# Inverse square root of every norm: one power on GpSimd in place of six small VectorE operations

## The chip, the cores and the metric

One Trainium2 chip, all 8 cores of it, each with two of the 16 sequences and no exchange between cores. The time is the device time of one execution in microseconds, that of the slowest core, as the median of several executions.

## What is computed

Four gated layers over x of 16 x 64 x 512, in float32, each an attention (or mixing) part and a feed-forward part, with a layer norm without weights ahead of each part:

```python
def _layernorm(x, axis=-1, eps=1e-05):
    m = jnp.mean(x, axis=axis, keepdims=True)
    v = jnp.var(x, axis=axis, keepdims=True)
    return (x - m) / jnp.sqrt(v + eps)

x = x + tanh(g_xattn[0]) * xattn0(_layernorm(x), ctx)      # 32 heads of 128, 8 key heads
x = x + tanh(g_ffn[0])   * ffn0(_layernorm(x))             # weights and activations rounded to 8 bits' range
x = x + tanh(g_xattn[1]) * xattn1(_layernorm(x), ctx, pos, mask)   # rotary, masked
x = x + tanh(g_ffn[1])   * ffn1(_layernorm(x))             # base weight plus experts of rank 64, routed by the mean
x = x + tanh(g_xattn[2]) * xattn2(_layernorm(x), ctx)      # keys and values of context and latents
x = x + tanh(g_ffn[2])   * ffn2(_layernorm(x))             # base weight plus two of eight experts of rank 16
x = x + tanh(g_xattn[3]) * xattn3(_layernorm(x), ctx)      # correlation over positions by Fourier matrices
x = x + tanh(g_ffn[3])   * ffn3(_layernorm(x))             # SwiGLU of width 1376
```

So there are eight norms: two to a layer, one row of 512 values to a token.

## The kernel before, in words

A core holds its 2 x 64 = 128 tokens as the 128 partitions of x_sb, 512 columns. Weights stream from HBM in 65 tiles of up to 128 x 2048 values through seven raw buffers; each is split in two halves into a high part, by ScalarE (HI steps, printed as line 1021), and a low part, by VectorE (LO steps, line 1220), and TensorE makes each product in three passes of high and low parts. A raw buffer is loaded anew once VectorE's LO step of its last tile is done; the loads are issued by SyncE.

The order of the work is written out by hand: strings of step names (START, HEAD, BODY, TAIL, FEED0 to FEED3, MIX) are joined to one list of steps, in which `hi` and `lo` place the next split. Every engine walks through the same list and runs the steps for which it has a handler, in that order, so the list fixes each engine's queue. Steps wait for each other by counts of one semaphore for each engine; `signals()` says which events a step gives on which engine, and `at(engine, step, event)` is the count to wait for. WARM steps are products that nobody reads, placed where TensorE would stand idle.

A norm is a step LN:a0 to LN:a3 (ahead of the attention part) or LN:f0 to LN:f3 (ahead of the feed-forward part); the text calls them a layer's first and second norm. VectorE's handler `norm` does all of it. Two values for each token, mean and variance, come from bn_stats and bn_aggr (lines 1236, 1237). Then seven operations on one column make the inverse square root `root`: half variance (1239), a guess from the bits of the number (1240), and five operations (1242 to 1246) that refine it. Each waits for the one before. Then:
- LN:a0, LN:a2 and LN:f0 are not centred ahead: z = (x - mean) * root is made behind the root (line 1249, into zn, for LN:f0 into zb), and TURN, the transposition of zn on TensorE into bank t (line 657), waits for it.
- the other five (the dictionary CENTRED) make zn = 512 x - row sum first (line 1235), so that TURN can go ahead, and put the root into something smaller: into the rotary table of the queries for LN:a1 (cossin_q, line 1252), into the gate and the averaging matrix same1 for LN:f1 (1257, 1260), into the gate for LN:f2 (1257), into the forward Fourier matrix for LN:a3 (fo3, 1254), into two columns for the tanh and the gate of LN:f3 (1263, 1264).

Behind TURN, ScalarE writes the high part of zT from bank t in two halves and VectorE the low part (line 1269, step "lo" of TURN). VectorE's queue holds LN, then TURN's low part.

GpSimd has few steps, in the order of the list: SCALE (probabilities times inverse sums, line 1606), KROPE and QROPE (the rotary sum, line 1590), QUANT0 (one product into q0t, line 1611, waits for zb of LN:f0), BLANK (two memsets, line 1583, once DOWN0 is done; in the list behind LN:a1), BIAS2 (the bias of layer 2's feed-forward part times its gate, line 1616, which waits for inputs loaded early; then x plus that bias, line 1619, which waits for the statistics of LN:f2; in the list behind LN:f2 and the step ROUTE2) and NORM3 (line 1627).

The first steps of the feed-forward part of layer 2 and of layer 1:

```python
FEED2 = """CONTEXT3:0 OUT:2 LN:f2 WARM:v:3:25 TURN:f2 CONTEXT3:1 ROUTE2 hi lo BIAS2 BASE2 HTURN2 BASE2LO ADD2 hi CONTEXT3:2
FEED1 = """OUT:1 LN:f1 lo WARM:v:11:3 TURN:f1 lo MEAN1 LORA1 hi lo ROUTE1 SCORE1 COEF1 hi hi lo BASE1 hi HTURN1 BASE1LO lo lo hi
```

Of the kernel before, what the change touches and what calls it, by code (L numbers as in the profile page):

```python
# [24 lines left out]
FAR = -3.0e38  # L25
MAGIC = 1.5 * 2.0 ** 23
QMAX, LIMIT, EPS = 127.0, 10.0, 1e-5
ROOT_SCALE = 1.5 ** (1 / 5)
GUESS_SCALE = ROOT_SCALE ** (1 / 3)
ROOT_GUESS = 519895977.0  # L30
I0, I3 = 256, 1376
EXPERTS, RANK, RANK1, ROUTER = 8, 16, 64, 128
GATE3 = 256
# [38 lines left out]
def signals(step):  # L72
# [6 lines left out]
    if kind == "LO":  # L79
        return dict(dve=["lo"])  # L80
    if kind == "LN":
        root = ["half", "guess", "a", "y", "t", "q", "r"]
        return dict(dve=["z", "stats", "moments"] + root + CENTRED[step[1]] if step[1] in CENTRED else ["stats", "moments"] + root + ["z"])
    if kind == "TURN":
        return dict(pe=["turned"], act=["hi0", "hi1"], dve=["lo"])
    if kind == "SPREAD":
# [322 lines left out]
def build(nc, dram, y):  # L409
# [15 lines left out]
    def at(who, step, event):  # L425

        return events[who, step, event]

    with ExitStack() as ctx:
        def sb(name, cols, dt=F32, stack=ctx):  # L430
            return stack.enter_context(nc.sbuf_tensor(name, [P, cols], dt))
# [12 lines left out]
        zT, ctxT = sb("zT", 2 * KC * P, F32R), sb("ctxT", 2 * KC * P, F32R)  # L444
        hid = sb("hid", 2 * KC * BC * 2 * S, F32R)
        ident, gates, tg = sb("ident_sb", P), sb("gates_sb", 16), sb("tanh_gates", 8)
        ln, lni, minus_magic = sb("ln", 18), sb("lni", 2, I32), sb("minus_magic", 1)
        bias, ssum, sinv = (sb(n, 2 * G) for n in ("bias", "ssum", "sinv"))
        raw = [sb("raw%d" % i, TILE) for i in range(RAW_SLOTS)]
        split = [sb("split%d" % i, 2 * TILE, F32R) for i in range(SPLIT_SLOTS)]  # L450
# [752 lines left out]
        def _(dve):  # L1203
# [23 lines left out]
            def norm(step):  # L1227
                tag = step[1]
                if tag == ("a", 0):
                    dve.wait_ge(loaded["x"], 16)  # L1230
                else:
                    dve.wait_ge(dve_done, at("dve", X_FROM[tag], "x"))
                if tag in CENTRED:

                    dve.tensor_scalar(zn[:, :], x[:, :], float(D), row_sum, ALU.mult, ALU.subtract).then_inc(dve_done, one(step, "z"))
                then(step, "stats", dve.bn_stats(ln[:, 0:6], x[:, :]))
                then(step, "moments", dve.bn_aggr(ln[:, 6:8], ln[:, 0:6]))
                square = float(D) ** 2 if tag in CENTRED else 1.0
                then(step, "half", dve.tensor_scalar(ln[:, 8:9], ln[:, 7:8], EPS, -0.5 * square, ALU.add, ALU.mult))
                then(step, "guess", dve.tensor_scalar(lni[:, 0:1], ln[:, 8:9].bitcast(I32), -0.5, ROOT_GUESS, ALU.mult, ALU.add))  # L1240
                guess, half_var, y = lni[:, 0:1].bitcast(F32), ln[:, 8:9], ln[:, 11:12]
                then(step, "a", dve.scalar_tensor_tensor(ln[:, 10:11], guess, half_var, guess, ALU.mult, ALU.mult))
                then(step, "y", dve.scalar_tensor_tensor(y, ln[:, 10:11], 1.5 * GUESS_SCALE ** 2, guess, ALU.add, ALU.mult))
                then(step, "t", dve.scalar_tensor_tensor(ln[:, 13:14], y, half_var, y, ALU.mult, ALU.mult))
                then(step, "q", dve.scalar_tensor_tensor(ln[:, 14:15], ln[:, 13:14], 5.0 / 3.0 * ROOT_SCALE ** 2, ln[:, 13:14], ALU.add, ALU.mult))
                then(step, "r", dve.scalar_tensor_tensor(root, ln[:, 14:15], 1.25 * ROOT_SCALE ** 4, y, ALU.add, ALU.mult))
                if tag not in CENTRED:
                    dst = zb if tag == ("f", 0) else zn
                    then(step, "z", dve.tensor_scalar(dst[:, :], x[:, :], ln[:, 6:7], root, ALU.subtract, ALU.mult))
                if tag == ("a", 1):  # L1250
                    dve.wait_ge(dve_done, at("dve", ("ROPE",), "table"))
                    dve.tensor_scalar(cossin_q[:, :], cossin[:, :], root, None, ALU.mult).then_inc(dve_done, one(step, "table"))
                if tag == ("a", 3):
                    dve.tensor_scalar(fo3[:, :], four[:, 0:P], root, None, ALU.mult).then_inc(dve_done, one(step, "matrix"))
                if tag in (("f", 1), ("f", 2)):
                    dve.wait_ge(act_done, at("act", ("GATES",), "gates"))
                    dve.tensor_tensor(scaled_gate, root, tg[:, 4 + tag[1]:5 + tag[1]], ALU.mult).then_inc(dve_done, one(step, "gate"))
                if tag == ("f", 1):
                    dve.wait_ge(loaded["route1"], 16)
                    dve.tensor_scalar(same1[:, :], route1[:, KC * ROUTER + EXPERTS:KC * ROUTER + EXPERTS + P], root, None, ALU.mult  # L1260
                                      ).then_inc(dve_done, one(step, "same"))
                if tag == ("f", 3):
                    dve.tensor_scalar(half_root, root, 0.5, None, ALU.mult).then_inc(dve_done, one(step, "tanh"))
                    then(step, "gated", dve.scalar_tensor_tensor(half_square, root, 0.5, root, ALU.mult, ALU.mult))
# [311 lines left out]
        def _(pool):  # L1576
# [50 lines left out]
                pool.tensor_tensor(per_channel, per_channel, sm3[:, 16 + h * n:16 + (h + 1) * n].unsqueeze(2).broadcast_to([P, n, S]), ALU.mult  # L1627
                                   ).then_inc(pool_done, one(step, "w"))

            run("pool", dict(NORM3=norm3, BLANK=blank, KROPE=keys_rope, QROPE=queries_rope, SCALE=scale_probs, QUANT0=quant0, BIAS2=bias2_add))  # L1630


def constants():
# [137 lines left out]
```

## Time and profile before

| | |
|---|---|
| runs | 327.57, 328.92, 329.12 us; median 328.92 |
| profiled execution | 327.73 us, span 325.7 us (core 2, the slowest of 8; the others 322.8 to 325.4) |
| TensorE busy | 298.2 us (92%) |
| VectorE busy | 256.7 us (79%) |
| ScalarE busy | 206.9 us (64%) |
| GpSimd busy | 43.8 us (13%), 39 instructions |
| read from HBM | 67.47 MB, mean 208 GB/s |

The span runs from a core's first instruction to its last; the time of the execution is some 2 us longer. PE is TensorE's products, PEld its loading of weights, DVE VectorE, ACT ScalarE, POOL GpSimd, SP SyncE. A row of the timeline has the start, the length, the engine, the line of the program, the operation, what it writes and reads, and in brackets how long the engine stood idle before it and what it waited for. The ends of TensorE's products are modelled, and times of GpSimd are rough.

### The profile page before, as it was taken

The page shows a single profiled execution, that of the slowest core. Times are in us where ns is not written, and L with a number is a line of the kernel's source. Part 1 is how long each engine was busy: PE and PEld are TensorE (multiplying, and loading weights), DVE is VectorE, ACT ScalarE, POOL GpSimd, SP SyncE. Part 2 cuts the span into 40 slices and gives each one's busy share as a digit, 9 for nine tenths or more (in the row PEclk, how much of TensorE's full clock was granted, in tenths as well). Part 3 has the DMA queues.
Part 4 walks back from the last instruction along what each step waited for, and adds up shares of the span by engine and source line. Part 5 has one row for each costly group of instructions (what it writes and reads, how often), then busy time and mean ns, then how long its engine had stood idle before and what let it go on. Part 6 is the DMA issues. An engine that isn't in the chain of part 4 may idle for free.

```text
span 325.7 us, 4764 instructions; the slowest of 8 cores (322.8 to 325.7 us)
## 1 busy us (share of the span) xinstructions
PE 298.2 (92%) x1630; PEld 249.7 (77%) x1630; DVE 256.7 (79%) x458; ACT 206.9 (64%) x435; POOL 43.8 (13%) x39
## 2 busy tenths in 40 slices
PE   5898999999999796999999988999989998998995
PEld 5677888878888684877888877779988766886883
DVE  3588758988799979989999767775688566989992
ACT  1869678689964446555988983253789553842670
POOL 0000111111200124143333300000012310000000
PEclk9999999999999986999999999999999997999999
DMA  6999999997569934659988545374455740330000
GB/s 189 316 338 334 339 336 351 336 328 276 192 235 273 302 137 162 185 202 284 332 279 296 192 146 193 129 248 164 174 170 217 258 180 0 132 98 0 2 0 32
DMA packets 11111, 68.04 MB, mean 209 GB/s; under 512 B 1360, under 2 KB 1744, under 8 KB 4048
## 3 DMA queue, kind: packets, MB, share of 16 engines
q1 hardware_dynamic: 11088, 67.74, 61.8%
q8 instruction: 13, 0.21, 0.3%
q14 instruction: 10, 0.08, 0.1%
HBM read 67.47 MB, written 0.26 MB: 208 GB/s over the span
## 4 chain that ended last, share of the span: by engine, by line
PE 51%; DVE 21%; ACT 12%; issue 6%; DMA 6%; POOL 2%; SPq 2%; ACTq 0%; POOLq 0%; DVEq 0%
PE bank_o L626 17%; PE bank_q L626 11%; DVE split L1220 8%; DMA raw<-in_weights 6%; PE bank_q L608 4%; ACT prob L1090 4%; PE bank_s L626 3%; ACT split L1021 3%; PE bank_v L782 3%; PE bank_s L761 3%; DVE bias L1344 2%; PE bank_p L770 2%; ACT OT L1021 1%; POOL qn L1590 1%; DVE x_sb L1214 1%
## 5 line engine op out<-in xcount | busy, mean ns | idle before, releaser
L1220 DVE TENSOR_TENSOR split<-raw,split 128x1024 fp32r<-128x1024 f32 (+2 forms) x130 | 149.9, 1183 | 16.7 <-ACT split L1021 16.4
L1021 ACT ACTIVATE split<-raw 128x1024 fp32r<-128x1024 f32 (+2 forms) x130 | 124.1, 1001 | 17.3 <-PE bank_o L626 7.8
L626 PE MATMUL bank_o<-split,OT 128*128 128x512 f32 (+1 forms) x240 | 60.9, 403 | 0.8 <-ACT OT L1021 0.8
L626 PE MATMUL bank_q<-split,zT 128*128 128x512 f32 (+1 forms) x240 | 59.7, 397 | 1.3 <-ACT KT L1021 1.3
L626 PEld LDWEIGHTS bank_q<-split,zT 128*128 128x128 f32 x240 | 44.3, 188 | 10.3 <-ACT KT L1021 1.7
L626 PEld LDWEIGHTS bank_o<-split,OT 128*128 128x128 f32 (+1 forms) x240 | 44.0, 189 | 10.7 <-issue 1.2
L1606 POOL TENSOR_TENSOR prob<-prob,sinv 128x512 f32<-128x512 f32 (+1 forms) x20 | 18.3, 914 | 171.5 <-DVE sinv L1353 171.5
L1090 ACT ACTIVATE prob<-bank_s,bias 128x128 f32<-128x128 f32 (+1 forms) x80 | 26.6, 346 | 21.1 <-DVE bias L1344 20.9
L1590 POOL TENSOR_TENSOR qn<-rotary 128x512 f32<-128x512 f32 x9 | 19.2, 2135 | 27.8 <-DVE rotary L1307 26.3
L782 PE MATMUL bank_v<-PT,V 128*128 128x256 f32 (+1 forms) x80 | 20.7, 381 | 1.4 <-DVE OT L1360 1.4
L608 PE MATMUL bank_q<-split,zT 128*128 128x512 f32 (+2 forms) x72 | 18.3, 398 | 2.7 <-ACT zT L1021 1.4
L761 PE MATMUL bank_s<-KT,QT 128*128 128x128 f32 (+2 forms) x160 | 20.7, 272 | 0.0
L1360 DVE TENSOR_TENSOR OT<-bank_v,OT 128x512 fp32r<-128x512 f32 (+1 forms) x20 | 13.7, 687 | 7.8 <-ACT OT L1021 7.8
L761 PEld LDWEIGHTS bank_s<-KT,QT 128*128 128x128 f32 (+1 forms) x160 | 19.7, 192 | 0.2
L608 PEld LDWEIGHTS bank_q<-split,zT 128*128 128x128 f32 x72 | 13.2, 203 | 7.4 <-ACT zT L1021 3.1
L1090 ACT ACTIVATION_READ_ACCUMULATOR prob<-bank_s,bias 128x1 f32 x80 | 16.4, 205 | 0.0
L782 PEld LDWEIGHTS bank_v<-PT,V 128*128 128x128 f32 (+1 forms) x80 | 13.7, 184 | 3.6 <-ACT PT L1021 1.3
L1021 ACT ACTIVATE zT<-bank_t 128x256 fp32r<-128x256 f32 x12 | 3.9, 380 | 18.8 <-PE bank_t L657 18.8
L1021 ACT ACTIVATE OT<-bank_v 128x512 fp32r<-128x512 f32 (+1 forms) x20 | 12.0, 602 | 5.4 <-PE bank_v L782 5.4
L770 PE MATMUL bank_p<-ident_sb,prob 128*128 128x128 f32 x80 | 12.3, 277 | 2.5 <-POOL prob L1606 2.5
L770 PEld LDWEIGHTS bank_p<-ident_sb,prob 128*128 128x128 f32 x80 | 9.5, 142 | 6.5 <-POOL prob L1606 5.0
L645 PEld LDWEIGHTS bank_v<-ident_sb 128*128 128x128 f32 x112 | 13.2, 192 | 1.1 <-issue 1.0
(221 smaller groups left out, 403.4 us busy)
## 6 DMA issues: line engine op xcount, KB each, us to landing
raw<-in_weights SPq DMA_DIRECT2D x54, 1024.0 KB, 7.9
raw<-in_weights SPq DMA_DIRECT2D x7, 768.0 KB, 4.5
inv<-in_ffn SPq DMA_DIRECT2D x1, 1152.0 KB, 23.3
four<-in_fourier SPq DMA_DIRECT2D x1, 832.0 KB, 8.7
rope_sb<-in_rope SPq DMA_DIRECT2D x1, 512.0 KB, 19.9
raw<-in_weights SPq DMA_DIRECT2D x1, 512.0 KB, 4.6
raw<-in_weights SPq DMA_DIRECT2D x1, 384.0 KB, 3.3
route_sb<-in_route SPq DMA_DIRECT2D x1, 324.0 KB, 8.5
```

What stands on the lines that cost most here:

```text
L608: mm = pe.matmul(out, rows[k][a], columns[k][b], start=a == b == k == 0, stop=a == 1 and k == n - 1)
L626: mm = pe.matmul(out, lhs[i][a], rhs[i][b], start=first and i == a == b == 0, stop=last and i == len(lhs) - 1 and (a, b) == passes[2][:2])
L645: pe.matmul(bank[name][:, 0:P], ident[:, :], ident[:, :], start=True, stop=True)
L761: mm = pe.matmul(bank[o][:, t * n:(t + 1) * n], QT[g % 2][0:hd, t * P:(t + 1) * P], KT[0:hd, k0:k0 + n], start=lay != 1, stop=lay != 1 or ...
L770: mm = pe.transpose(bank["p"][:, t * P:(t + 1) * P], prob[g % 2][:, t * P:(t + 1) * P], ident[:, :])
L782: mm = pe.matmul(bank["v"][0:hd, b * n:(b + 1) * n], V[:, v0:v0 + hd], PT[:, b * n:(b + 1) * n], start=True, stop=True)
L1021: act.activation(dst, src, ACT.Copy, **scaled).then_inc(act_done, one(step, event))
L1090: ins = act.activation(dst, bank["s%d" % (g % 2)][:, t * n:(t + 1) * n], ACT.Exp, bias=bias[:, c:c + 1], scale=-1.0, accum_out=ssum[:, c:c ...
L1220: dve.tensor_tensor(w[:, 1, half(i, h)], raw[i % RAW_SLOTS][:, half(i, h)], f(w[:, 0, half(i, h)]), ALU.subtract).then_inc(dve_done, one(s ...
L1360: dve.tensor_tensor(lo, bank["v"][0:hd, :].rearrange("p (b g q) -> p b g q", b=BC, g=G), f(hi), ALU.subtract).then_inc(dve_done, one(step, ...
L1590: pool.tensor_tensor(dst[:, :], turned[0][:, :], turned[1][:, :], ALU.add).then_inc(pool_done, one(step, "out"))
L1606: pool.tensor_tensor(pr, pr, inv, ALU.mult).then_inc(pool_done, one(step, "p"))
```

## The change

The constants of the old root go. The seven operations on one column become one on VectorE, variance plus eps (times 512 squared for the centred norms), and one power on GpSimd with the exponent -0.5 from a column lnp that is set once, ahead of the first norm. VectorE waits for it in the handler of the norm. GpSimd gets a handler for LN, so that the power stands in its queue where LN stands in the list.

```diff
--- before.py
+++ after.py
@@ -25,9 +25,6 @@
 FAR = -3.0e38
 MAGIC = 1.5 * 2.0 ** 23
 QMAX, LIMIT, EPS = 127.0, 10.0, 1e-5
-ROOT_SCALE = 1.5 ** (1 / 5)
-GUESS_SCALE = ROOT_SCALE ** (1 / 3)
-ROOT_GUESS = 519895977.0
 I0, I3 = 256, 1376
 EXPERTS, RANK, RANK1, ROUTER = 8, 16, 64, 128
 GATE3 = 256
@@ -79,8 +76,8 @@
     if kind == "LO":
         return dict(dve=["lo"])
     if kind == "LN":
-        root = ["half", "guess", "a", "y", "t", "q", "r"]
-        return dict(dve=["z", "stats", "moments"] + root + CENTRED[step[1]] if step[1] in CENTRED else ["stats", "moments"] + root + ["z"])
+        first = ["power"] if step[1] == ("a", 0) else []
+        return dict(pool=["root"], dve=first + (["z", "stats", "moments", "var"] + CENTRED[step[1]] if step[1] in CENTRED else ["stats", "moments", "var", "z"]))
     if kind == "TURN":
         return dict(pe=["turned"], act=["hi0", "hi1"], dve=["lo"])
     if kind == "SPREAD":
@@ -444,7 +441,7 @@
         zT, ctxT = sb("zT", 2 * KC * P, F32R), sb("ctxT", 2 * KC * P, F32R)
         hid = sb("hid", 2 * KC * BC * 2 * S, F32R)
         ident, gates, tg = sb("ident_sb", P), sb("gates_sb", 16), sb("tanh_gates", 8)
-        ln, lni, minus_magic = sb("ln", 18), sb("lni", 2, I32), sb("minus_magic", 1)
+        ln, lnp, minus_magic = sb("ln", 18), sb("lnp", 1), sb("minus_magic", 1)
         bias, ssum, sinv = (sb(n, 2 * G) for n in ("bias", "ssum", "sinv"))
         raw = [sb("raw%d" % i, TILE) for i in range(RAW_SLOTS)]
         split = [sb("split%d" % i, 2 * TILE, F32R) for i in range(SPLIT_SLOTS)]
@@ -1227,6 +1224,7 @@
             def norm(step):
                 tag = step[1]
                 if tag == ("a", 0):
+                    dve.memset(lnp[:, :], -0.5).then_inc(dve_done, one(step, "power"))
                     dve.wait_ge(loaded["x"], 16)
                 else:
                     dve.wait_ge(dve_done, at("dve", X_FROM[tag], "x"))
@@ -1236,14 +1234,8 @@
                 then(step, "stats", dve.bn_stats(ln[:, 0:6], x[:, :]))
                 then(step, "moments", dve.bn_aggr(ln[:, 6:8], ln[:, 0:6]))
                 square = float(D) ** 2 if tag in CENTRED else 1.0
-                then(step, "half", dve.tensor_scalar(ln[:, 8:9], ln[:, 7:8], EPS, -0.5 * square, ALU.add, ALU.mult))
-                then(step, "guess", dve.tensor_scalar(lni[:, 0:1], ln[:, 8:9].bitcast(I32), -0.5, ROOT_GUESS, ALU.mult, ALU.add))
-                guess, half_var, y = lni[:, 0:1].bitcast(F32), ln[:, 8:9], ln[:, 11:12]
-                then(step, "a", dve.scalar_tensor_tensor(ln[:, 10:11], guess, half_var, guess, ALU.mult, ALU.mult))
-                then(step, "y", dve.scalar_tensor_tensor(y, ln[:, 10:11], 1.5 * GUESS_SCALE ** 2, guess, ALU.add, ALU.mult))
-                then(step, "t", dve.scalar_tensor_tensor(ln[:, 13:14], y, half_var, y, ALU.mult, ALU.mult))
-                then(step, "q", dve.scalar_tensor_tensor(ln[:, 14:15], ln[:, 13:14], 5.0 / 3.0 * ROOT_SCALE ** 2, ln[:, 13:14], ALU.add, ALU.mult))
-                then(step, "r", dve.scalar_tensor_tensor(root, ln[:, 14:15], 1.25 * ROOT_SCALE ** 4, y, ALU.add, ALU.mult))
+                dve.tensor_scalar(ln[:, 8:9], ln[:, 7:8], EPS, square, ALU.add, ALU.mult).then_inc(dve_done, one(step, "var"))
+                dve.wait_ge(pool_done, at("pool", step, "root"))
                 if tag not in CENTRED:
                     dst = zb if tag == ("f", 0) else zn
                     then(step, "z", dve.tensor_scalar(dst[:, :], x[:, :], ln[:, 6:7], root, ALU.subtract, ALU.mult))
@@ -1627,7 +1619,12 @@
                 pool.tensor_tensor(per_channel, per_channel, sm3[:, 16 + h * n:16 + (h + 1) * n].unsqueeze(2).broadcast_to([P, n, S]), ALU.mult
                                    ).then_inc(pool_done, one(step, "w"))
 
-            run("pool", dict(NORM3=norm3, BLANK=blank, KROPE=keys_rope, QROPE=queries_rope, SCALE=scale_probs, QUANT0=quant0, BIAS2=bias2_add))
+            def norm(step):
+
+                pool.wait_ge(dve_done, at("dve", step, "var"))
+                pool.tensor_tensor(ln[:, 12:13], ln[:, 8:9], lnp[:, :], ALU.pow).then_inc(pool_done, one(step, "root"))
+
+            run("pool", dict(LN=norm, NORM3=norm3, BLANK=blank, KROPE=keys_rope, QROPE=queries_rope, SCALE=scale_probs, QUANT0=quant0, BIAS2=bias2_add))
 
 
 def constants():
```

## Rows read from the trace of the kernel before

**Rows 1.** Page, part 2: granted clock and DMA share in 40 slices of 8.1 us.

```profile
PEclk9999999999999986999999999999999997999999
DMA  6999999997569934659988545374455740330000
```

**Rows 2.** Spans and granted TensorE clock of two cores.

```profile
core 2: 325.7 us, clock 0.978
core 3: 323.3 us, clock 0.994
```

**Rows 3.** Timeline at layer 2's first norm: start us, us, instruction [idle before <-releaser].

```profile
217.71 0.15 DVE L1239 TENSOR_SCALAR ln<-ln 128x1 f32<-128x1 f32 x1
...
218.98 0.16 DVE L1246 SCALAR_TENSOR_TENSOR ln<-ln 128x1 f32<-128x1 f32 x1
219.17 0.55 DVE L1249 TENSOR_SCALAR zn<-x_sb,ln 128x512 f32<-128x512 f32 x1
...
219.78 0.66 PE L657 MATMUL bank_t<-ident_sb,zn 128*128 128x128 f32 x4 [0.72 <-DVE zn L1249]
```

**Rows 4.** Timeline at layer 0's second norm.

```profile
105.31 0.55 DVE L1249 TENSOR_SCALAR zb<-x_sb,ln 128x512 bf16<-128x512 f32 x1
...
106.00 1.19 POOL L1611 TENSOR_TENSOR q0t<-zb,inv 128x512 f32<-128x512 bf16 x1 [15.63 <-DVE zb L1249]
106.55 1.73 DVE L1220 TENSOR_TENSOR split<-raw,split 128x1024 fp32r<-128x1024 f32 x1 [0.69 <-ACT split L1021]
```

**Rows 5.** Timeline of GpSimd alone.

```profile
36.42 1.04 POOL L1606 TENSOR_TENSOR prob<-prob,sinv 128x512 f32<-128x512 f32 x1 [36.00 <-DVE sinv L1353]
...
113.97 2.12 POOL L1590 TENSOR_TENSOR qn<-rotary 128x512 f32<-128x512 f32 x1 [6.78 <-DVE rotary L1307]
...
141.18 0.62 POOL L1606 TENSOR_TENSOR prob<-prob,sinv 128x256 f32<-128x256 f32 x1 [2.14 <-DVE sinv L1353]
...
256.14 1.57 POOL L1616 TENSOR_SCALAR bias_sb<-bias_sb,tanh_gates 128x512 f32<-128x512 f32 x1
```

**Rows 6.** Chain that ended last: start us, us, what.

```profile
37.52 0.66 PE bank_p L770 x4
```

**Rows 7.** Page, part 5: busy us and mean ns of one, idle before.

```profile
L1220 DVE TENSOR_TENSOR split<-raw,split 128x1024 fp32r<-128x1024 f32 (+2 forms) x130 | 149.9, 1183 | 16.7 <-ACT split L1021 16.4
```

**Rows 8.** Timeline at layer 1's first norm.

```profile
124.78 0.93 DVE L1235 TENSOR_SCALAR zn<-x_sb,ln 128x512 f32<-128x512 f32 x1
124.81 1.48 POOL L1583 MEMSET prob<- 128x640 f32 x2 [0.62 <-DVE x_sb L1214]
...
127.70 4.40 PE L608 MATMUL bank_q<-split,zT 128*128 128x512 f32 x12 [0.47 <-ACT zT L1021]
```

**Rows 9.** Instructions that read or write ln: duration ns min/median/max, first and last start us.

```profile
L1242 DVE SCALAR_TENSOR_TENSOR ln<-lni,ln x8: 219/219/809, 5.0 to 296.9; 128x1 f32<-128x1 f32 x8
...
L1235 DVE TENSOR_SCALAR zn<-x_sb,ln x5: 485/487/934, 124.8 to 295.2; 128x512 f32<-128x512 f32 x5
```

**Rows 10.** Timeline at layer 1's second norm.

```profile
203.24 0.28 DVE L1260 TENSOR_SCALAR same<-route_sb,ln 128x128 f32<-128x128 f32 x1
...
203.63 1.13 PE L870 MATMUL bank_s<-same,zn 128*128 128x128 f32 x8 [1.21 <-issue]
```

**Rows 11.** Timeline at layer 2's second norm.

```profile
266.73 1.27 POOL L1619 TENSOR_TENSOR x_sb<-x_sb,bias_sb 128x512 f32<-128x512 f32 x1 [9.02 <-DVE ln L1236]
...
267.14 0.65 ACT L1021 ACTIVATE zT<-bank_t 128x256 fp32r<-128x256 f32 x2
267.21 0.81 DVE L1242 SCALAR_TENSOR_TENSOR ln<-lni,ln 128x1 f32<-128x1 f32 x1
...
268.97 0.69 DVE L1269 TENSOR_TENSOR zT<-bank_t,zT 128x512 fp32r<-128x512 f32 x1
```

**Rows 12.** Timeline at layer 3's first norm.

```profile
278.00 1.95 PE L645 MATMUL bank_v<-ident_sb 128*128 128x128 f32 x16
```

**Rows 13.** Timeline at layer 3's second norm.

```profile
299.03 0.76 PEld L608 LDWEIGHTS bank_q<-split,zT 128*128 128x128 f32 x4 [0.45 <-DVE zT L1269]
```

## The prediction, made before the changed kernel was run

> **What bounds the kernel now.** I read the page's slices first. The DMA engines stand at nine tenths or more in the first nine slices, to about 73 us, and later mostly below [rows 1]; so the start is paid by the weights, and what follows is a chain between engines. The granted clock falls in slices 15 and 16 (114 to 130 us) and in slice 34 (269 to 277 us) [rows 1], around the norms of the second layer's start and of the third layer's end, where TensorE waits for small VectorE work. Cores with more of this are longer: 2.4 us lie between core 2 and core 3 [rows 2]. Then I looked at each of the eight norms in the timeline: what starts when the root is ready, and what else holds that work back. Only where the root comes last is the change worth anything.
>
> One norm's root is seen best in the third layer's first norm. The half variance ends at 217.71 + 0.15 = 217.86, five more steps and the last one at 218.98 follow, and the normalised rows start at 219.17 [rows 3]. VectorE does nothing else in these 1.31 us. TensorE waits 0.72 us for the result [rows 3].
>
> **The change, part by part.** Per norm, half variance becomes variance (same form, no change in time) and six instructions go: the 1.31 us. In their place come a signal to GpSimd, one power there, and a signal back. A signal from VectorE to GpSimd costs 0.14 us: zb ends at 105.86, GpSimd starts at 106.00 [rows 4]. One from GpSimd took 0.06 us: an operation from 36.42, 1.04 long, ends at 37.46 and TensorE starts at 37.52 [rows 5, 6]. So a root comes 1.31 - 0.14 - 0.06 = 1.11 us sooner, less the power's own time, P. P is the unknown. Below: L1606 takes 1.04 us for 512 columns and 0.62 for 256 [rows 5], which leaves 2 x 0.62 - 1.04 = 0.20 us for no columns; I assume that a power is not cheaper than this multiplication. Above: the longest GpSimd operation of this trace, 2.12 us [rows 5]. One column is nearest to the 0.20; I allow as much again for the arithmetic of a power, an estimate without a row, and take P = 0.4. The root then comes 0.7 us sooner. The memset of the exponent, once, lies in the wait for x: nothing.
>
> What this is worth, norm by norm:
> - Layer 0, first: nothing. Weights are late for 70 us more [rows 1]; if that cover went, 0.7.
> - Layer 0, second: the split behind zb waits 0.69 us for ScalarE [rows 4], so the root is not what it lacks. But this split took 1.73 us where the mean is 1.18 [rows 4, 7], ending 1.09 after GpSimd's product (106.00 + 1.19 = 107.19), a split's own length: it stood until GpSimd was done. With zb 0.7 sooner the product ends at 106.5 and the split runs free: 0.5.
> - Layer 1, first: TensorE works on the transposed z without the root, its 12 products taking 4.40 us at the low clock [rows 8], and they do not wait. The memsets of BLANK are behind the power in GpSimd's queue now and no longer hold zn (0.93 us against a median of 0.49 [rows 8, 9]); they may hold the table's scaling instead. Either way it is covered by those 12 products: 0.
> - Layer 1, second: TensorE waits 1.21 us for the scaled averaging matrix, which ends 0.11 before TensorE starts at 203.63 [rows 10]: the full 0.7.
> - Layer 2, first: the full 0.7; TensorE's wait of 0.72 [rows 3] caps it.
> - Layer 2, second: here the queue matters. GpSimd scales the bias (1.57 us [rows 5]) long before this norm; the new power is put ahead of that in its queue, so the scaling now runs right behind the power, while VectorE wants its scaled gate, an operation with two inputs in SBUF. Such a one took 0.81 us against a median of 0.22 and ended with GpSimd's addition (267.21 + 0.81 = 268.02; 266.73 + 1.27 = 268.00) [rows 9, 11]: it was held. The variance is ready some 0.22 before 267.21, as in rows 3; so the power ends at 266.99 + 0.14 + 0.4 = 267.53, the scaling at 269.10, the gate (0.16, as the last step in rows 3) at 269.3, where the subtraction into zT starts, at 268.97 before [rows 11]: a loss of 0.3. Bounds: without the hold that subtraction starts when ScalarE has written zT, 267.14 + 0.65 = 267.79 [rows 11], a gain of 1.15.
> - Layer 3, first: TensorE runs warming products from 278.00 to 279.95 [rows 12] and takes the root's work behind them; 0.2, bounds 0 and 0.7.
> - Layer 3, second: loading waits 0.45 us on the subtraction behind the root [rows 13]: 0.4.
>
> Sum: 0.5 + 0.7 + 0.7 - 0.3 + 0.2 + 0.4 = 2.2 us. The profiled execution took 327.73 us with a span of 325.7, so it would be 325.5; the median of the runs shown, 328.92, lies 1.2 above the profiled one, and on its scale the forecast is 326.7.
>
> The hold is also what the Trainium skill says (SBUF — State Buffer, Who interferes with whom): a VectorE instruction with two SBUF inputs contends with a GpSimd instruction that reads SBUF, and the one that starts first keeps the shared ports for its whole length. By that rule the sum is 2.2; if a one-column gate slipped past, it would be 3.6.
>
> **The rivals.**
> - The power is slow, on the other side. It decides at the same place in every norm: the root is late from P = 1.11 on. At P = 1.6 each root is 0.5 late: 0.5 in layer 1's second, layer 2's first and both of layer 3, 1.5 in layer 2's second (0.3 + 1.2), 0.2 in layer 1's first as its cover runs out: 3.7, so 332.6. Layer 0's second stays covered by its 0.69. At P = 2.12 it is 1.0 four times, 2.0 and 0.5: 6.5, so 335.4. For it: the trace has no row of a power at all. Against it: one column only.
> - It comes out even. At P = 0.9, 0.2 each in layer 1, layer 2 and at the end, 0.3 in layer 0, 0.1 in layer 3, less 0.8 at the bias: 0.2, so 328.7.
> - The hold at the bias does not happen, P = 0.4: 3.65, so 325.3; with P = 0.2 it is 4.1, 324.8.
> - The first power alone is long. GpSimd's first TENSOR_TENSOR, at 36.42, took 1.04 us [rows 5], as the others of its kind; that speaks against. If a first power took 6 us, VectorE would begin its splits that much later; the weights hide some, but the splits also free the buffers of the next weights. Halfway between hidden and paid, 3 us less the 2.2: about 329.7. The Trainium skill (GPSIMD Engine Reference, Instruction dispatch) puts the first call to a freshly loaded kernel at some 6 us.
>
> **How the numbers follow.** Forecast case 0.45, no hold 0.05, even 0.20, slow power 0.25, long first power 0.05. A measurement of this kernel tells about 0.5% from nothing, 1.64 us. The forecast needs P up to 0.55 for that, so nearly all of its case and that of no hold count as faster: 0.47. Same 0.21, from the even case mostly. Slower 0.32: slow power, and what the first power and the clock may cost. The clock's 2.4 us between cores can move either way if a wait of TensorE grows or shrinks. The range runs from 324.6, a power of 0.2 with no hold, to 333.0, just past a power of 1.6; a power of 2.12 lies outside. The likeliest case's own range is 326.2 (P = 0.2) to 327.3 (P = 0.55), and 325.3 to 328 with the scatter of the runs shown (327.57 to 329.12).
>
> **What would show it.** The power's row on GpSimd near 0.4 us, and z behind the variance by some 0.6 instead of 1.31. The split in layer 0's second norm back at 1.2. In layer 2's second norm the scaled gate long (over 1.5 us) behind the bias scaling, and the subtraction into zT no sooner than before. GpSimd's BLANK behind the power and zn at 0.49 in layer 1. TensorE's wait of 1.21 us down by 0.7. It is wrong if the power's row is over 1 us, if the gate is short, or if the granted clock falls in more slices than before.

## The result, and the profile after

The changed kernel takes 324.55 us (median; 323.64 to 325.17), the kernel before 329.02; the ratio is 0.9867 with a 95% interval of 0.9823 to 0.9911, some 4.5 us faster. Measured once more (the last kernel of the experiments), the same change gave 0.9911 (0.9875 to 0.9947), some 2.9 us. Executions in which the cores of a whole die show a lower clock are left out of all these comparisons. The forecast of 326.7 had the sign and half of the size; 324.55 lies 0.05 below the low end of its range, 324.6. The profiled execution took 323.64 us with a span of 321.9 (core 0; the others 320.3 to 321.8), against 327.73 and 325.7.

The instructions on the norms' column ln, over the whole execution (duration in ns min/median/max, first and last start in us):

```profile
L1237 DVE TENSOR_SCALAR ln<-ln x8: 153/153/155, 4.9 to 293.0; 128x1 f32<-128x1 f32 x8
L1625 POOL TENSOR_TENSOR ln<-ln,lnp x8: 547/548/568, 5.1 to 293.2; 128x1 f32<-128x1 f32 x8
L1233 DVE TENSOR_SCALAR zn<-x_sb,ln x5: 486/487/489, 123.2 to 291.6; 128x512 f32<-128x512 f32 x5
...
L1244 DVE TENSOR_SCALAR cossin_q<-cossin,ln x1: 1257/1257/1257, 125.4 to 125.4; 128x256 f32<-128x256 f32 x1
```

The power is L1625: 0.55 us every time, the first no longer than the others. The last row is the rotary table of the queries (L1252 before), 1.26 us where it took 0.36 before. Layer 2's first norm, in the timeline, against [rows 3]:

```profile
215.60 0.15 DVE L1237 TENSOR_SCALAR ln<-ln 128x1 f32<-128x1 f32 x1
215.83 0.55 POOL L1625 TENSOR_TENSOR ln<-ln,lnp 128x1 f32<-128x1 f32 x1 [14.80 <-DVE ln L1237]
216.41 0.55 DVE L1241 TENSOR_SCALAR zn<-x_sb,ln 128x512 f32<-128x512 f32 x1 [0.66 <-POOL ln L1625]
...
217.01 0.42 PEld L654 LDWEIGHTS bank_t<-ident_sb,zn 128*128 128x128 f32 x4 [0.26 <-DVE zn L1241]
```

From the end of the variance, 215.60 + 0.15 = 215.75, to z at 216.41 are 0.66 us where there were 1.31: the root comes 0.65 sooner, and TensorE's loading waits 0.26 us on z. Layer 0's second norm, against [rows 4]:

```profile
104.37 0.55 POOL L1625 TENSOR_TENSOR ln<-ln,lnp 128x1 f32<-128x1 f32 x1 [13.68 <-DVE ln L1237]
...
104.96 0.55 DVE L1241 TENSOR_SCALAR zb<-x_sb,ln 128x512 bf16<-128x512 f32 x1 [0.67 <-POOL ln L1625]
...
105.66 1.18 POOL L1603 TENSOR_TENSOR q0t<-zb,inv 128x512 f32<-128x512 bf16 x1 [0.73 <-DVE zb L1241]
...
106.85 1.23 DVE L1217 TENSOR_TENSOR split<-raw,split 128x1024 fp32r<-128x1024 f32 x1 [1.34 <-ACT split L1018]
...
110.83 0.66 PE L800 MATMUL bank_p<-ident_sb,q 128*128 128x128 f32 x4 [0.41 <-DVE q L1385]
```

GpSimd's product now ends at 105.66 + 1.18 = 106.84, just as the split starts, and the split takes 1.23 us, not 1.73. TensorE waits 0.41 us for the quantised rows. Before, it waited 0.91 us for them, on every core within 0.02; this is core 2's row, not shown in [rows 4]:

```profile
111.02 0.66 PE L803 MATMUL bank_p<-ident_sb,q 128*128 128x128 f32 x4 [0.91 <-DVE q L1393]
```

Layer 1's first norm, against [rows 8]:

```profile
123.24 0.49 DVE L1233 TENSOR_SCALAR zn<-x_sb,ln 128x512 f32<-128x512 f32 x1
...
124.81 0.55 POOL L1625 TENSOR_TENSOR ln<-ln,lnp 128x1 f32<-128x1 f32 x1 [2.17 <-DVE ln L1237]
125.31 1.20 POOL L1575 MEMSET prob<- 128x640 f32 x2
125.39 1.26 DVE L1244 TENSOR_SCALAR cossin_q<-cossin,ln 128x256 f32<-128x256 f32 x1 [0.66 <-POOL ln L1625]
...
126.16 4.47 PE L605 MATMUL bank_q<-split,zT 128*128 128x512 f32 x12 [0.47 <-ACT zT L1018]
```

zn is back to 0.49 us, and the memsets, now behind the power, hold the table until 125.39 + 1.26 = 126.65; they end at 125.31 + 1.20 = 126.51. TensorE's 12 products run 4.47 us at the low clock as before. Layer 1's second norm, against [rows 10]:

```profile
201.13 0.28 DVE L1252 TENSOR_SCALAR same<-route_sb,ln 128x128 f32<-128x128 f32 x1
...
201.52 1.13 PE L867 MATMUL bank_s<-same,zn 128*128 128x128 f32 x8 [0.56 <-issue]
```

TensorE's wait for the averaging matrix fell from 1.21 us to 0.56, by 0.65. Layer 2's second norm, against [rows 11], where the forecast expected a loss:

```profile
264.53 0.55 POOL L1625 TENSOR_TENSOR ln<-ln,lnp 128x1 f32<-128x1 f32 x1 [10.83 <-DVE ln L1237]
...
265.06 1.57 POOL L1608 TENSOR_SCALAR bias_sb<-bias_sb,tanh_gates 128x512 f32<-128x512 f32 x1
265.11 0.16 DVE L1249 TENSOR_TENSOR ln<-ln,tanh_gates 128x1 f32<-128x1 f32 x1 [0.66 <-POOL ln L1625]
...
265.28 0.69 DVE L1261 TENSOR_TENSOR zT<-bank_t,zT 128x512 fp32r<-128x512 f32 x1
...
266.72 1.29 POOL L1611 TENSOR_TENSOR x_sb<-x_sb,bias_sb 128x512 f32<-128x512 f32 x1
...
267.22 0.81 DVE L1453 CAST rt<-ix 128x2 f32<-128x2 uint32 x1
```

The scaled gate is L1249. It starts 0.05 us after GpSimd's scaling of the bias and takes 0.16 us: it is not held. The subtraction into zT follows at 265.28, 1.92 us behind the start of the statistics where it was 3.08. What is held is a cast of ROUTE2, two columns wide: 0.81 us, to the end of the addition at 266.72 + 1.29 = 268.01. Last the page's granted clock, against [rows 1]:

```profile
PEclk9999999999999996999999999999999999999999
```

Slices 15 and 34 are at full clock now; slice 16 (122 to 130 us) has stayed low.

The whole in stretches, each from the start of BATCH_NORM_STATS2 of one norm to that of the next (the last one to the start of the small read of the accumulator that ends the last addition to x, DVE_READ_ACCUMULATOR), read from the timeline of every core; medians of the eight cores in us. "Steps back", "two powers" and "set apart" are experiments below:

| stretch | before | after | steps back | two powers | set apart |
|---|---|---|---|---|---|
| layer 0 second to layer 1 first | 21.38 | 20.43 | 20.95 | 20.79 | 20.43 |
| layer 1 first to second | 75.22 | 75.70 | 75.64 | 75.68 | 75.09 |
| layer 1 second to layer 2 first | 16.00 | 15.35 | 15.98 | 15.87 | 15.34 |
| layer 2 first to second | 49.13 | 48.70 | 49.23 | 49.22 | 48.68 |
| layer 2 second to layer 3 first | 10.71 | 10.00 | 10.75 | 10.51 | 9.36 |
| layer 3 first to second | 18.80 | 18.66 | 18.82 | 18.69 | 18.67 |
| layer 3 second to the end | 27.46 | 27.21 | 27.42 | 27.32 | 27.20 |
| sum | 218.70 | 216.05 | 218.79 | 218.08 | 214.77 |

The medians give 2.65 us. The time is that of the slowest core, and before, such a core has stretches that the median hides. Core 2 needs 22.75 in the first stretch and 10.93 in the fifth, where cores with undisturbed clock need 21.37 and 10.48: 1.38 + 0.45 = 1.8 us more. Its stretches sum to 220.19, those of core 0 after to 216.03: 4.2 us, the difference of the two profiled executions (4.1). So between these two cores some 2.3 us are shorter steps and 1.8 are clock.

That split is read from one pair of executions. Over all executions on record that list their cores, the slowest core's mean granted clock is 0.984 or less in 25 of 30 of the kernel before, and in 1 of 10 of the changed kernel; counting every core, in 108 of 240 and 3 of 80. In the profile before, the four cores at 0.984 or less are those with low clock near 270 us, two of them near 113 us as well. So the lower clock before is no accident of one execution; its share of the gain is less certain. Where the gain came out as some 2.9 us, 2.3 us of shorter steps would leave 0.6 for the clock, by this estimate.

The gain of 0.65 us in layer 2's first norm does not last through its stretch. VectorE is 0.64 us ahead for 27.2 us behind the statistics, then stands idle for 0.26 us ahead of a copy of queries, where before (second row, core 2) it did not:

```profile
242.32 0.69 DVE L1327 TENSOR_SCALAR QT<-bank_t 96x512 f32<-96x512 f32 x1 [0.26 <-issue]
```

```profile
244.72 0.68 DVE L1335 TENSOR_SCALAR QT<-bank_t 96x512 f32<-96x512 f32 x1
```

This pause is on all 80 cores of the ten traces in which all eight roots come from GpSimd, and on none of the 24 of the kernel before and the two below that have steps back. What makes it is not shown.

### The profile page after: what moved, and what is told of

The parts are those of the page before. It is cut to its first block, busy times and chain, and to the rows that moved or that the text cites. A ratio compares the mean times of both kernels' runs of the same rounds, so it can differ in the third digit from the quotient of the medians.

```text
span 321.9 us, 4725 instructions; the slowest of 8 cores (320.3 to 321.9 us)
## 1 busy us (share of the span) xinstructions
PE 295.8 (92%) x1630; PEld 247.9 (77%) x1630; DVE 248.6 (77%) x411; ACT 207.2 (64%) x435; POOL 47.9 (15%) x47
## 4 chain that ended last, share of the span: by engine, by line
PE 55%; DVE 18%; ACT 10%; DMA 6%; issue 5%; POOL 2%; SPq 2%; ACTq 0%; DVEq 0%; POOLq 0%
PE bank_o L623 17%; PE bank_q L623 11%; DVE split L1217 7%; DMA raw<-in_weights 6%; PE bank_q L605 4%; ACT prob L1087 4%; PE bank_s L623 3%; PE bank_v L779 3%; PE bank_s L758 3%; ACT split L1018 2%; PE bank_p L767 2%; DVE bias L1336 2%; PE bank_v L642 2%; SPq L552 1%; ACT OT L1018 1%
## 5 line engine op out<-in xcount | busy, mean ns | idle before, releaser
L623 PEld LDWEIGHTS bank_q<-split,zT 128*128 128x128 f32 x240 | 44.3, 188 | 10.4 <-ACT KT L1018 1.7
L1625 POOL TENSOR_TENSOR ln<-ln,lnp 128x1 f32<-128x1 f32 x8 | 4.4, 551 | 73.6 <-DVE ln L1237 73.6
```

Source lines behind the costliest of these rows:

```text
L623: mm = pe.matmul(out, lhs[i][a], rhs[i][b], start=first and i == a == b == 0, stop=last and i == len(lhs) - 1 and (a, b) == passes[2][:2])
```

## The experiments

**Where the gain comes from.** Two kernels with all eight norms changed. The first has VectorE's seven operations of the kernel before back (one scales the variance, six make the root) but keeps the order of GpSimd's queue, whose step now waits for the last of them and computes nothing:

```diff
+STEPS = {(part, lay) for part in "af" for lay in range(4)}
...
+                if tag in STEPS:
+                    then(step, "half", dve.tensor_scalar(ln[:, 8:9], ln[:, 7:8], EPS, -0.5 * square, ALU.add, ALU.mult))
...
+                    then(step, "r", dve.scalar_tensor_tensor(root, ln[:, 14:15], 1.25 * ROOT_SCALE ** 4, y, ALU.add, ALU.mult))
...
+                if step[1] in STEPS:
+                    pool.wait_ge(dve_done, at("dve", step, "r"))
+                    return
```

> The six small VectorE steps are back in every norm; GpSimd has no power but waits at the place of LN in its queue until the last step is done, so BLANK and the scaling of layer 2's bias stay where the change put them. Theory (the gain is the shorter root, and a TensorE clock that falls less often because of it): between the statistics of neighbouring norms the stretches are as in the kernel before where only the root counts (layer 1 second to layer 2 first 16.0 us, layer 2 first to its second 49.1), layer 0 second to layer 1 first is some 0.4 below 21.4 since zn is not held, given back behind it; layer 2 second to layer 3 first loses the 0.6 us hold of step L1242 but gets one behind it; in all 327 to 329 us. Rival (the gain is the new order of GpSimd's queue): the time is within 1 us of the changed kernel's 324.6.

Its ratio to the kernel before is 1.0023 (0.9987 to 1.006), and in the table its stretches are those of the kernel before where the root counts. Of the queue's new order alone, 0.43 us come in the first stretch (zn not held) and 0.42 go in the second (here the table takes 0.80 us). The rival falls. In layer 2's second norm the cast of ROUTE2 is held there too (1.02 us), so the hold only moved.

The second computes each power twice (the signals at the ends of the lines are left out):

```diff
+                pool.tensor_tensor(ln[:, 14:15], ln[:, 8:9], lnp[:, :], ALU.pow)
                 pool.tensor_tensor(ln[:, 12:13], ln[:, 8:9], lnp[:, :], ALU.pow)
```

> Every norm computes its power twice on GpSimd, the second one is used; nothing else differs from the changed kernel. Theory: each root comes 0.5 to 0.55 us later, so nearly all of the root's gain goes: layer 1 second to layer 2 first 15.35 + 0.55 = 15.9 us, layer 2 first to its second 48.7 + 0.4, layer 3 second to the end 27.2 + 0.2; layer 0's second norm loses at most 0.5 (the product on GpSimd meets the split again). In all 1.8 to 2.5 us slower than the changed kernel, 326.5 to 327, and up to 1.5 more if the clock falls again near 113 us. Rival (two powers in a row overlap, or the root is hidden in most norms): under 0.7 us slower.

Measured stretch by stretch: +0.36, 0.0, +0.52, +0.52, +0.51, 0.03 and 0.11, together 2.03 us. The profiled execution took 327.21, 3.6 more than the changed kernel's: its slowest core, 0, is one of two on which the clock fell near 113 us, and needs 22.27 in the first stretch instead of 20.79. A root later by 0.52 us costs that length in three places, a part in one, and little in layer 3. The theory holds, and the rival falls.

**Layer 0's second norm, and the clock behind it.** The seven operations back in this norm alone, and no step on GpSimd for it:

```diff
+STEPS = {("f", 0)}
...
+                if tag in STEPS:
+                    then(step, "half", dve.tensor_scalar(ln[:, 8:9], ln[:, 7:8], EPS, -0.5 * square, ALU.add, ALU.mult))
...
```

> The changed kernel with the six small steps back in layer 0's second norm alone. Theory: GpSimd's product runs into the split again, 1.73 us instead of 1.23; the stretch from layer 0's second to layer 1's first statistics grows from 20.4 by 0.5 to 20.9 on cores whose clock stays, and the low clock near 113 to 117 us is back on some cores, which then need 22.3; in all 0.5 to 1.9 us slower than the changed kernel. Rival (the low clock near 113 us has nothing to do with this norm): no core shows it, and the kernel is 0.5 us slower.

The stretch is 20.93 on seven cores (0.5 above the changed kernel) and 22.28 on core 1, the one with low clock near 113 us. The profiled execution took 326.49 us, with another slowest core, 2; the ratio, 0.992 (0.9884 to 0.9956), can't be told from the changed kernel's. So the stretches show this, and not the time. TensorE's row for 113 to 118 us, of core 2 before and of core 0 after (length of the window, busy time and instructions of PE, PEld, DVE, ACT and POOL, granted clock, DMA share, GB/s):

```profile
113.00:118.00 5.00, 4.73 (x28) 4.76 (x29) 3.07 (x7) 0.70 (x2) 2.12 (x1) 0.66 0.76 283
```

```profile
113.00:118.00 5.00, 4.96 (x43) 4.99 (x44) 4.28 (x10) 2.25 (x3) 2.13 (x1) 1.00 0.68 239
```

In the same 5 us TensorE is busy in both, but at a mean granted clock of 0.66 it gets through 28 instructions, and through 43 at 1.00. The mean hides the two levels: from 114 to 117 us core 2 has 0.50, that is 1.2 GHz, and at 1.00 it is 2.4 GHz. Does its wait just before decide this? Two kernels with fewer warming products (9 and 7, not 11) in the step ahead, nothing else later:

```diff
-FEED0 = """lo OUT:0 LN:f0 VALUES:1:1 hi KEYS:1:1 hi hi hi lo WARM:p:11:0 QUANT0 lo QTURN0:0
+FEED0 = """lo OUT:0 LN:f0 VALUES:1:1 hi KEYS:1:1 hi hi hi lo WARM:p:9:0 QUANT0 lo QTURN0:0
```

The second kernel has WARM:p:7:0 there.

> The changed kernel with 9 in place of 11 warming products in the step behind layer 0's second norm (18 in place of 22 on TensorE), so TensorE waits 0.9 us for the quantised rows in place of 0.4, as in the kernel before, while nothing else is later. Theory (a longer wait of TensorE there is what lets the clock fall near 113 us on some cores): one to three of the eight cores show low clock between 105 and 119 us and need 21.8 us from layer 0's second to layer 1's first statistics, the others 20.4. Rival (the fall hangs on something else in the kernel before): none does.

> The same with 7 in place of 11 warming products, so TensorE waits some 1.4 us there. Theory: more cores fall than with 9, three or more of eight. Rival: none falls, all need 20.4 us.

The transposition of the quantised rows on a core whose clock fell, with 9 (core 3) and with 7 (core 5):

```profile
109.93 0.66 PE L800 MATMUL bank_p<-ident_sb,q 128*128 128x128 f32 x4 [0.85 <-DVE q L1385]
```

```profile
110.43 0.66 PE L800 MATMUL bank_p<-ident_sb,q 128*128 128x128 f32 x4 [1.30 <-DVE q L1385]
```

With 9 products one core fell (21.79 us), with 7 three did (21.7 to 21.9); the others needed 20.4. So the fall costs 1.35 us of the stretch without anything being computed later. The times, 324.65 and 324.84 us, are 0.8 to 1.2 above the changed kernel's two profiled ones; with 9 products the slowest core is again not the one that fell. Over all traces of this study, by TensorE's wait at this place:

| wait | kernels | cores with low clock near 113 us |
|---|---|---|
| 0.4 us | the changed kernel twice, and five with its layer 0 | 0 of 56 |
| 0.8 to 0.9 us | before, steps back, two powers, steps back in this norm, 9 products | 8 of 40 |
| 1.3 us | 7 products | 3 of 8 |

The theory holds in direction; with counts so small the shares are rough. Fewer products can't be the reason by themselves: 7 of the 8 falls at 0.8 to 0.9 us are in kernels with all 11. Whether a wait of 0.4 us rules such falls out stays open: in 3 of the 10 executions of the changed kernel one core has a mean clock of 0.982 or 0.983, like the fallen core with 9 products (0.982), and no trace shows where these three lost it. The fall near 270 us (four of eight cores before) is in no other trace, the kernel with the steps back included, so it seems not to be the power that removed it. That leaves the new order of GpSimd's queue; this is argued from one trace on either side, and which part of the order it would be was not tried.

**What GpSimd holds on VectorE.** First, the gate made later by two small steps on VectorE:

```diff
+                if tag == ("f", 2):
+                    for i in range(2):
+                        then(step, "idle%d" % i, dve.tensor_scalar(ln[:, 10:11], root, 0.5, None, ALU.mult))
```

> Two more one-column steps on VectorE between the root and the scaled gate of layer 2's second norm, so the gate comes 0.4 us after the start of GpSimd's scaling of the bias instead of 0.05. First theory (the gate slipped past since it reached the ports before the scaling did): now it is held to the end of the scaling, 1.1 to 1.2 us long instead of 0.16. Second theory (a GpSimd operation with one tensor input does not hold a VectorE operation with two): it still takes 0.16 us, and the stretch from layer 2's second to layer 3's first statistics grows by at most 0.4 from 10.0.

```profile
265.45 1.57 POOL L1611 TENSOR_SCALAR bias_sb<-bias_sb,tanh_gates 128x512 f32<-128x512 f32 x1
...
265.87 0.28 DVE L1252 TENSOR_TENSOR ln<-ln,tanh_gates 128x1 f32<-128x1 f32 x1
...
267.10 1.28 POOL L1614 TENSOR_TENSOR x_sb<-x_sb,bias_sb 128x512 f32<-128x512 f32 x1
...
267.99 0.42 DVE L1456 CAST rt<-ix 128x2 f32<-128x2 uint32 x1
```

The gate (L1252) starts 0.42 us into the scaling and takes 0.28 us: 0.12 longer, but not held to the end at 267.02. The first theory falls. The stretch stays at 9.99, although two steps were added: they are taken from the cast's hold (0.42 us, to the end of the addition at 268.38). This says that the stretch hangs on the addition; the version set apart, below, tests it. Next, the same scaling in the form with two tensor inputs:

```diff
-pool.tensor_scalar(bias2[:, 0:D], bias2[:, 0:D], tg[:, 6:7], None, ALU.mult)
+pool.tensor_tensor(bias2[:, 0:D], bias2[:, 0:D], tg[:, 6:7].broadcast_to([P, D]), ALU.mult)
```

> The changed kernel with GpSimd's scaling of the bias as an operation with two tensor inputs (the gate as a column read again for every element), like the scaling of the probabilities: 1.04 us long. Theory (what decides a hold is whether the GpSimd operation has two tensor inputs, or none as the memset against a one-input operation, and the one-input scaling holds nothing): the scaled gate of layer 2's second norm is now held, about 1.0 us long in place of 0.16. Rival (the gate is too early or too small to be held): it stays at 0.16 to 0.3 us.

```profile
265.09 1.04 POOL L1608 TENSOR_TENSOR bias_sb<-bias_sb,tanh_gates 128x512 f32<-128x512 f32 x1
265.16 0.99 DVE L1249 TENSOR_TENSOR ln<-ln,tanh_gates 128x1 f32<-128x1 f32 x1 [0.66 <-POOL ln L1625]
```

The gate starts 0.07 us behind the scaling and ends with it, 0.99 us long: held. So it is not the early start that lets the gate past the other form. The stretch is 10.07 all the same, as the shorter scaling lets the addition end before the cast (0.17 us). And the scaling ahead of the norm, so that the addition is behind the power:

```diff
-FEED2 = """CONTEXT3:0 OUT:2 LN:f2 WARM:v:3:25 TURN:f2
+FEED2 = """CONTEXT3:0 OUT:2 BIAS2S LN:f2 WARM:v:3:25 TURN:f2
```

BIAS2S is the scaling as a step of its own; BIAS2 keeps the addition.

> The changed kernel with GpSimd's scaling of layer 2's bias put ahead of the norm in its queue, where its inputs have long been there; the addition of the bias to x is then right behind the power. Theory (in the changed kernel the cast of ROUTE2 is held 0.6 us by that addition, and the stretch from layer 2's second to layer 3's first statistics, 10.0 us, hangs on it): the addition runs from 265.1 to 266.4, ahead of the cast, which takes 0.17 us, and the stretch is 9.4 us, if the scaled gate slips past the addition as it slipped past the scaling. Rival (an addition with two tensor inputs holds the gate as it held step L1242 before): the gate is 1.2 us long, the subtraction into zT comes 1.1 us later, and the stretch is 10.4 us or more.

```profile
265.59 1.27 POOL L1615 TENSOR_TENSOR x_sb<-x_sb,bias_sb 128x512 f32<-128x512 f32 x1
...
265.65 1.22 DVE L1251 TENSOR_TENSOR ln<-ln,tanh_gates 128x1 f32<-128x1 f32 x1 [0.69 <-POOL ln L1629]
266.80 0.68 DVE L1263 TENSOR_TENSOR zT<-bank_t,zT 128x512 fp32r<-128x512 f32 x1
```

The rival is right in what it says of the gate, which is held by the addition (1.22 us): the subtraction into zT starts 2.92 us behind the statistics (263.88), 1.0 later than in the changed kernel (1.92), and the stretch is 10.33, just short of the 10.4 said. The ratio is 0.9896 (0.9862 to 0.9929).

**The memsets.** BLANK ahead of layer 1's first norm:

```diff
-        """BLANK QUERIES:1:0 lo lo hi hi QROPE:0
+        """QUERIES:1:0 lo lo hi hi QROPE:0
...
-    KROPE:1 lo hi DOWN0 KTURN:1 hi LN:a1 TURN:a1 lo hi"""
+    KROPE:1 lo hi DOWN0 KTURN:1 hi BLANK LN:a1 TURN:a1 lo hi"""
```

> The changed kernel with BLANK ahead of layer 1's first norm in the list, so the memsets run ahead of the power and hold zn again, and not the scaling of the rotary table. Theory (neither hold counts, TensorE's 12 products at the low clock cover both): layer 0 second to layer 1 first is 20.9 us in place of 20.4, the next stretch 75.2 in place of 75.7, the sum unchanged within 0.2. Rival (the table's hold of 0.9 us costs something): the sum of both is 0.4 to 0.9 us below the changed kernel's 96.1.

The first stretch is 20.90, the second 74.67 by the median and 74.3 to 75.7 by core. The sum of both, core by core, has a median of 95.8; for the changed kernel it is 96.1 in one profile and 95.8 in the other. That is no difference for the median core, as the theory had it. But the three cores with only some 3.5 us of low clock come to 95.2 to 95.4, and such cores of the changed kernel to 95.5 or 95.6: there the table's hold counts, less the hold of zn that came back. On two of the eight cores zn is held through both memsets, for 1.50 us, and the first stretch is 21.5; on the other six it takes 0.93 us, as before. The next kernel shows what all the holds cost.

**All three holds removed.** The scaling early, the addition behind the gate, BLANK behind the table:

```diff
-pool.wait_ge(dve_done, at("dve", ("DOWN0",), "x"))
+pool.wait_ge(dve_done, at("dve", ("LN", ("a", 1)), "table"))
-pool.wait_ge(dve_done, at("dve", ("LN", ("f", 2)), "stats"))
+pool.wait_ge(dve_done, at("dve", ("LN", ("f", 2)), "gate"))
```

> The changed kernel with GpSimd's other work set apart from VectorE's: the bias is scaled ahead of layer 2's second norm, the addition waits until the scaled gate is done, and BLANK waits until the rotary table of layer 1's first norm is scaled. Theory (the three holds, on the table, the gate and the cast, cost what the segments of the former runs say): table 0.35 us, gate 0.16, cast 0.17; layer 2 second to layer 3 first 9.4 us in place of 10.0; layer 1 first to second 74.75 on cores whose clock stays high, unchanged on the others; in all 0.6 to 1.0 us below the changed kernel. Rival (the chain there hangs on something else, as TensorE's products): below 0.3 us.

```profile
265.05 0.16 DVE L1251 TENSOR_TENSOR ln<-ln,tanh_gates 128x1 f32<-128x1 f32 x1 [0.69 <-POOL ln L1629]
...
265.36 1.28 POOL L1615 TENSOR_TENSOR x_sb<-x_sb,bias_sb 128x512 f32<-128x512 f32 x1 [0.34 <-DVE ln L1251]
...
267.14 0.17 DVE L1455 CAST rt<-ix 128x2 f32<-128x2 uint32 x1
```

Gate 0.16 and cast 0.17 us, the table 0.35; the fifth stretch is 9.34 to 9.36 on every core, 0.64 less, as the hold of the cast. Layer 1 first to second depends on the clock: 74.23 on the core with full clock (75.16 after), 74.6 with some 3.4 us of low clock (75.14), 75.6 to 76.1 with some 6.8 us (75.7 to 76.1). The theory had said 74.75 for the first two kinds. Only the long low clock covers the table's hold. The ratio is 0.9872 (0.983 to 0.9914), beside the changed kernel run again on the same chip:

> The changed kernel as it is, beside the run above on the same chip. Theory: 324 to 325 us, ratio to the kernel before 0.985 to 0.99, and again no core with a low clock near 113 to 117 us nor near 270 us. Rival (that these falls were absent was luck): one to three cores show one of them.

Its ratio is 0.9911 (0.9875 to 0.9947), just above the 0.985 to 0.99 said, and no core of the profiled execution shows low clock near 113 or 270 us. The profiled executions are 322.89 and 323.83 us; the intervals overlap, so that the version set apart is faster is shown by the stretches (0.64 on all cores), not by the timing.

## Why the prediction was right in sign, and wrong in two steps

- **The power's time.** Taken as 0.4 us between 0.20 and 2.12, measured 0.55. The signals were as read from the rows. The root comes 0.65 sooner, 0.7 was said.
- **Layer 0, first:** the first power took 0.55 us too, and z starts 0.67 us behind the variance there as elsewhere; the rival of a long first one falls, and the 6 us cited for it were not paid here.
- **Layer 0, second:** 0.5 forecast; 0.50 by the experiment on this norm alone, by the way described.
- **Layer 1, first:** 0 forecast, and 0 in sum for the cores with the long low clock: zn gives back 0.43 us in one stretch, and with the table held for 0.9 us the next one is as much longer. That the 12 products always cover the table was too much: without its hold the others are 0.5 to 0.9 us shorter.
- **Layer 1, second; layer 2, first:** 0.7 each; 0.65 in both places. The stretch behind the second is shorter by 0.43 only, as VectorE's pause of 0.26 us late in it gives the rest back. The kernel with the steps back in layer 0 alone has the same steps there and no pause, and needs 48.48, not 48.70. The prediction followed a gain only to its first user.
- **Layer 2, second: the first step that failed.** The prediction let GpSimd's scaling hold the gate and made it a loss of 0.3. It read the hold of L1242 rightly, but that was by an addition with two tensor inputs, and it carried this over to an operation with one. The gain at the subtraction was 1.16 (1.15 was the other bound); 0.6 of it went to the cast behind the addition, a wait the prediction did not look for, and the stretch gained 0.48 by the cores with undisturbed clock. The short gate is what the prediction itself named as a sign of being wrong, and the rival in which it happens had a chance of 0.05.
- **Layer 3:** 0.2 and 0.4 forecast, 0.14 and 0.25 measured.
- **The clock: a term that was missing, the second step that failed.** The steps sum to some 2.3 us between the two slowest cores. That this is near the 2.2 forecast is luck in part: the sign at layer 2's second norm was wrong, and smaller gains elsewhere (a power of 0.55 us, the pause, layer 3) made up for it. The other 1.8 us of that pair are the two falls on the slowest core before. The prediction named the clock as something that could go either way and gave it no term, but the time is that of slowest cores, of which 25 in 30 have a clock of 0.984 or less. The row with TensorE's wait of 0.91 us ahead of 113 us was not looked up.
- **The range.** Its low end, 324.6, is called a power of 0.2 us with no hold, which the rival puts at 324.8. That the result comes out at this edge has another reason: the power was slower than 0.2, and the clock gave what the steps did not.

The Trainium skill (SBUF — State Buffer, Who interferes with whom) states that a VectorE instruction with two SBUF inputs contends with a GpSimd instruction that reads SBUF. Here the addition and the two-input scaling held it so, 1.22 and 0.99 us; the one-input scaling reads SBUF too and did not, 0.16 and 0.28 us, and there the measurement decides, for a VectorE operation of one column. The same section states that a VectorE operation in a two-port mode, which a tensor_scalar can enter, and a GpSimd operation shut each other out, and that the one issued first goes first. The memsets and the table agree with this, 1.26 us; zn and the memsets agree less well, as zn starts 0.03 us ahead of them by the trace [rows 8] and takes 0.93 us, though GpSimd's times are rough.

## What to carry to other kernels

A chain of small dependent operations can be cheaper on another engine in one operation, even a slow one: count the chain from its input to its user (1.31 us) against two signals and the operation (0.66), then read the other engine's queue behind the new operation: what ran early may now run beside work that it holds, and making it wait for that work (as in the version set apart) can be worth as much as a norm. With a time that is the slowest of eight cores, ask of every wait of TensorE whether the clock falls behind it: 0.5 us of wait decided over 1.35 us on one core in five.

## What was not expected of the hardware

- A power of one column takes 0.55 us on GpSimd; two of them in a row make the root 0.52 us later.
- GpSimd's operation with one tensor input (1.57 us) does not hold a one-column VectorE operation with two; those with two inputs do, to their end, also a cast of two columns (0.81 us). Whether a wide VectorE operation would be held by the first kind no trace shows.
- Two memsets in a row can hold a one-input VectorE operation through both (1.26 us on all eight cores; zn for 1.50 us on two cores of one kernel), or let it in between them, as zn before: it takes 0.93 us, and the two memsets 1.48 instead of 1.20.
- VectorE can pause at a place that nothing it waits for explains: 0.26 us ahead of one copy, the same on 80 cores, gone in the kernels with steps back.
